# Cross-attention with a routed expert layer: projection arrays stored token-major, and the first block's work issued in another order

### What is the reference?

```python
x = x + xattn(layernorm(x), ctx, mask)   # RMS norms, rope, 4 query heads of 32, one kv head,
                                         # softmax over 128 ctx tokens, output projection
src = layernorm(x)
# feed-forward part: attention ACROSS THE 32 SEQUENCES, for each of the 128 tokens, 16 heads of 8
q, k, v = split(src @ in_proj_w.T + in_proj_b, 3)
scores  = einsum('bhst', q, k) * 8 ** -0.5         # s, t: sequences (32); b: token (128)
y = ln(src + (softmax(scores) @ v) @ out_w.T + out_b)
# top 2 of 8 experts by softmax(y @ gate_w.T + gate_b), weights renormalised
moe = sum_e combine_e * (relu(y @ w1[e].T + b1[e]) @ w2[e].T + b2[e])
return x + ln(y + moe)
```

### Which lines change?

The three arrays become [feature, token, sequence]. `block_a` now writes them, and reads `src_all` for its projections, with a step between the elements; `block_b` reads them in rows without one. In `block_a` the orders of all engines change: the mask products are issued bank by bank in the pass before, as each bank of probabilities has been copied out; attending stands right behind the scores; the turn of the reciprocals moves behind it and to another bank; normalising x and ctx moves to the head of a pass, and the statistics are taken three groups ahead (with a fifth buffer of x). In the last group the reciprocals' broadcast and both projections use separate banks, and VectorE copies out the last k. The filler is written in six DMAs, one in each of the first six passes and ahead of the store of the residual, where there were eight behind it.

```diff
-            k_all = sb("k_all", [P, S, T], ctx=heads)
-            q_all = sb("q_all", [P, S, T], ctx=heads)
-            src_all = sb("src_all", [P, S, T], ctx=heads)
+            k_all = sb("k_all", [P, T, S], ctx=heads)
+            q_all = sb("q_all", [P, T, S], ctx=heads)
+            src_all = sb("src_all", [P, T, S], ctx=heads)
...
-    XR, CR = 4, 3
+    XR, CR = 5, 3
...
+        def ts_of(tensor, g):
+            return tensor[:, :, g * GB:(g + 1) * GB].rearrange("p t s -> p s t")
+
+        def rear_bank(g, last):
+            return last if g + 1 == NG else r0
...
+            load_c(CR)
             for g in range(NG):
-                if g + CR < NG:
-                    load_c(g + CR)
+                if g + CR + 1 < NG:
...
                 if g + XR < NG:
                     load_x(g + XR)
+                if g < 6:
+                    sp.dma_start(xs_blk[g * (XS_BLOCKS // 6):(g + 1) * (XS_BLOCKS // 6)].rearrange("n p x -> p n x"),
+                                 fill[:, :, :].rearrange("p q c -> p (q c)").unsqueeze(1).to_broadcast(
+                                     [P, XS_BLOCKS // 6, 4 * RW])).then_inc(filled, 16)
                 sp.wait_ge(src_sb, g * GB + GB)
                 sp.dma_start(res_g[g], x1[:, g % 2]).then_inc(stored[g % 2], 16)
-                sp.dma_start(xs_blk[g * (XS_BLOCKS // NG):(g + 1) * (XS_BLOCKS // NG)].rearrange("n p x -> p n x"),
-                             fill[:, :, :].rearrange("p q c -> p (q c)").unsqueeze(1).to_broadcast(
-                                 [P, XS_BLOCKS // NG, 4 * RW])).then_inc(filled, 16)
...
-                nc.scalar.activation(rec_t[:, :], f0[0:16, 0:P], ACT.Copy).then_inc(rect_sb, 1)
+                nc.scalar.activation(rec_t[:, :], f1[0:16, P:2 * P], ACT.Copy).then_inc(rect_sb, 1)
...
-                nc.scalar.activation(src_all[:, g * GB:(g + 1) * GB, :], r0[:, :], ACT.Copy).then_inc(rear_sb, 1)
+                nc.scalar.activation(ts_of(src_all, g), r0[:, :].rearrange("p (s t) -> p s t", s=GB), ACT.Copy).then_inc(rear_sb, 1)
...
-                nc.scalar.activation(q_all[:, g * GB:(g + 1) * GB, :], r0[:, :], ACT.Identity,
+                nc.scalar.activation(ts_of(q_all, g), rear_bank(g, f0)[:, :].rearrange("p (s t) -> p s t", s=GB), ACT.Identity,
                                      bias=q_bias[:, 0:1], scale=FD ** -0.5).then_inc(rear_sb, 1)
...
-                nc.scalar.activation(k_all[:, g * GB:(g + 1) * GB, :], r0[:, :], ACT.Identity,
+                nc.scalar.activation(ts_of(k_all, g), r0[:, :].rearrange("p (s t) -> p s t", s=GB), ACT.Identity,
                                      bias=vec[:, V_INB + 1:V_INB + 2]).then_inc(rear_sb, 1)
...
                 if mid:
-                    evac_rec(g - 1)
-                if rear:
-                    evac_src(g - 2)
-                if g == 1:
-                    weights_hi(8, r0)
-                if mid:
                     evac_enc(g - 1)
                 if front:
                     evac_x(g + 1)
                     evac_c(g + 1)
                 if rear:
-                    evac_bq(g - 2)
+                    evac_src(g - 2)
                 if g == 0:
                     weights_hi(2, r0)
                     weights_hi(3, r1)
                 if g == 1:
-                    weights_hi(9, r0)
+                    weights_hi(8, r0)
+                if mid:
+                    evac_rec(g - 1)
                 if head:
                     evac_neg(g)
                 if rear:
+                    evac_bq(g - 2)
+                if 2 <= g <= NG:
                     evac_bk(g - 2)
                 if g == 0:
                     weights_hi(4, r0)
                     weights_hi(5, r1)
                 if g == 1:
-                    weights_hi(10, r0)
+                    weights_hi(9, r0)
...
+                    evac_probs(g, 2)
                     if g == 1:
                         weights_hi(11, r0)
-                    if front:
-                        evac_v(g + 1)
-                    evac_probs(g, 2)
                     evac_probs(g, 3)
+                if front:
+                    evac_v(g + 1)
...
+            def last_back_k():
+                dve.wait_ge(rear_ps, 3 * NG)
+                nc.vector.tensor_scalar(ts_of(k_all, NG - 1), f1[:, :].rearrange("p (s t) -> p s t", s=GB),
+                                        vec[:, V_INB + 1:V_INB + 2], None, ALU.add).then_inc(rear_sb, 1)
...
             nc.vector.tensor_scalar(mask_bf[:, :], mask_u8[:, :], FILL, -FILL, ALU.mult, ALU.add).then_inc(const, 1)
+            stats_in(1)
+            norm_x(1)
             rotate_q(0)
             rotate_k(0)
             nc.vector.tensor_copy(sel_a[:, :, :, :].rearrange("r b h s -> r (b h) s"),
                                   ident[0:16, 0:16].unsqueeze(2).to_broadcast([16, 16, T])).then_inc(const, 1)
             nc.vector.tensor_copy(spread[:, :, :, :].rearrange("r b h d -> r (b h) d"),
                                   ident[0:16, 0:16].unsqueeze(2).to_broadcast([16, 16, HD])).then_inc(const, 1)
-            stats_in(1)
-            norm_x(1)
+            stats_in(2)
 
...
                 head, front, mid = g < NG, g + 1 < NG, 1 <= g <= NG
@@ -565,28 +581,28 @@
                 if g == 0:
                     weights_lo(2, r0)
                     weights_lo(3, r1)
-                if mid:
-                    scale_enc(g - 1)
-                if front:
-                    rotate_q(g + 1)
+                if g + 2 < NG:
+                    norm_x(g + 2)
                 if g == 0:
                     weights_lo(4, r0)
                     weights_lo(5, r1)
+                if front:
+                    rotate_q(g + 1)
                 if mid:
+                    scale_enc(g - 1)
                     residual(g - 1)
-                if front:
-                    rotate_k(g + 1)
                 if g == 0:
                     weights_lo(6, r0)
                     weights_lo(7, r1)
-                if g + 2 < NG:
-                    stats_in(g + 2)
+                if front:
+                    rotate_k(g + 1)
+                if g + 3 < NG:
+                    stats_in(g + 3)
                 if mid:
                     shifts(g - 1)
                 if head:
                     reciprocals(g)
-                if g + 2 < NG:
-                    norm_x(g + 2)
+            last_back_k()
...
             for g in range(NG + 1):
-                if g < NG:
-                    sums(g, 0)
+                if g + 2 < NG:
+                    norm_ctx(g + 2)
                 if g + 1 < NG:
                     rotated(g + 1)
                 if g < NG:
+                    sums(g, 0)
                     sums(g, 1)
                 if g >= 1:
                     rstd_1(g - 1)
-                if g + 2 < NG:
-                    rstd_of_inputs(g + 2)
-                    norm_ctx(g + 2)
+                if g + 3 < NG:
+                    rstd_of_inputs(g + 3)
...
-                if g >= 2:
-                    pe.wait_ge(rect_sb, g - 1)
+                if g >= 1:
+                    pe.wait_ge(k_rdy, 3 * g)
...
+            def mask(g, b):
+                if g >= 1:
+                    pe.wait_ge(pt_sb, 4 * g - 4 + b + 1)
+                rows = slice(b * S, (b + 1) * S)
+                one = b * S + g * GB + b
+                nc.tensor.matmul(ps_s[:, b, :], ident_bf[rows, one:one + 1].to_broadcast([S, T]),
+                                 mask_bf[rows, :].unsqueeze(1).to_broadcast([S, NH, T]), start=True, stop=False,
+                                 skip_group_check=True)
+
             def scores(g):
-                if g >= 1:
-                    pe.wait_ge(pt_sb, 4 * g)
-                for b in range(GB):
-                    rows = slice(b * S, (b + 1) * S)
-                    one = b * S + g * GB + b
-                    nc.tensor.matmul(ps_s[:, b, :], ident_bf[rows, one:one + 1].to_broadcast([S, T]),
-                                     mask_bf[rows, :].unsqueeze(1).to_broadcast([S, NH, T]), start=True, stop=False,
-                                     skip_group_check=True)
                 pe.wait_ge(q_rdy, g + 1)
...
             def turn_rec(g):
                 pe.wait_ge(recs_sb, 2 * g + 2)
-                pe.wait_ge(k_rdy, 3 * min(g + 2, NG))
-                nc.tensor.transpose(f0[0:16, 0:P], row_rec[:, :], ident[:, :]).then_inc(rect_ps, 1)
+                pe.wait_ge(mt_sb, min(g + 3, NG))
+                if g + 2 >= NG:
+                    pe.wait_ge(v_sb, NG)
+                nc.tensor.transpose(f1[0:16, P:2 * P], row_rec[:, :], ident[:, :]).then_inc(rect_ps, 1)
...
-                if g >= 1:
+                if 1 <= g < NG - 1:
                     pe.wait_ge(rear_sb, 3 * g)
+                if g + 1 == NG:
+                    pe.wait_ge(k_rdy, 3 * NG)
                 for b in range(GB):
-                    mm = nc.tensor.matmul(r0[:, b * T:(b + 1) * T], spread[:, b, :, :], rec_t[:, :], start=True, stop=True)
```

(92 more changed lines are left out.)

### What did one profiled run look like?

One profiled execution on the slowest core, in us unless ns is written; L12 is line 12 of the kernel. 1 busy time (PEld: TensorE's weight loads), 2 busy tenths in 40 slices (PEclk: granted clock), 3 DMA queues, 4 the chain that ended last, 5 costly groups with the idle time before them and its releaser, 6 DMA issues.

```text
span 685.8 us, 15988 instructions
## 1 busy us (share of the span) xinstructions
PE 498.1 (73%) x6397; PEld 403.9 (59%) x6397; DVE 290.3 (42%) x1009; ACT 294.7 (43%) x495; POOL 266.0 (39%) x272
## 2 busy tenths in 40 slices
PE   3678897778854878798888878408999999994000
PEld 2557565556531656677666757307999999993000
DVE  3876655765222215424533554421222222232993
ACT  1256454444424555645545462004454544441231
POOL 1255433554201000325133244541565656565353
PEclk9899988999765769858756896557999999997555
DMA  7800996334445000111120111254567676751452
GB/s 219 240 2 27 377 371 206 119 105 157 174 173 202 5 2 2 42 56 33 34 64 17 49 53 41 63 187 121 159 195 242 195 233 194 232 164 26 145 137 61
DMA packets 67965, 87.92 MB, mean 128 GB/s; under 512 B 9165, under 2 KB 40600, under 8 KB 67892
## 3 DMA queue, kind: packets, MB, share of 16 engines
q1 hardware_dynamic: 61412, 77.93, 35.9%
q0 software_dynamic: 4992, 8.54, 3.8%
q10 hardware_dynamic: 1488, 0.43, 0.3%
HBM read 44.18 MB, written 42.94 MB: 127 GB/s over the span
## 4 chain that ended last, share of the span: by engine, by line
PE 43%; ACT 7%; issue 7%; POOL 5%; DMA 2%; DVE 2%; SPq 0%; POOLq 0%; ACTq 0%
PE bank L1770 12%; PE bank L1606 5%; ACT k_bd L1121 4%; PE bank_s L1589 3%; PE bank_s L1628 3%; POOL sorted_rows L1530 2%; PE bank L1669 2%; PE bank L1646 2%; PE bank_s L1759 2%; PE bank_s L1761 2%; PE bank_s L1760 2%; PE bank L1759 2%; PE bank_s L1747 2%; PE bank L1761 2%; PE bank L1760 2%
## 5 line engine op out<-in xcount | busy, mean ns | idle before, releaser
L1549 POOL DMA_INDIRECT expert_rows<-ex,k_bd x92 | 90.9, 988 | 83.5 <-DVE ex L1441 61.6
L1770 PE MATMUL bank<-k_bd,k_all 128*128 128x128 f32 x736 | 85.9, 275 | 0.0
L1770 PEld LDWEIGHTS bank<-k_bd,k_all 128*128 128x128 f32 x736 | 84.1, 192 | 0.1
L1530 POOL DMA_INDIRECT sorted_rows<-x_row,dest x64 | 64.5, 1008 | 32.5 <-issue 17.0
L1207 ACT ACTIVATE k_all<-bank_s,k_bd 128x512 f32<-128x512 f32 x46 | 31.7, 689 | 80.9 <-PE bank_s L1761 80.8
L1519 POOL TENSOR_TENSOR rstd<-var,neg_half 128x4 f32<-128x4 f32 x8 | 8.5, 1057 | 131.2 <-DVE var L1309 131.2
L1606 PE MATMUL bank<-wv_m,src_all 128*32 128x128 f32 x1024 | 50.3, 342 | 12.0 <-ACT v_bd L1128 6.8
L1434 DVE TENSOR_TENSOR x_lo<-bank_s,x_hi 128x512 fp32r<-128x512 f32 x23 | 15.9, 692 | 88.5 <-ACT x_hi L1199 88.5
L1606 PEld LDWEIGHTS bank<-wv_m,src_all 128*32 128x32 f32 x1024 | 41.3, 209 | 19.5 <-ACT v_bd L1128 10.9
L622 POOL TENSOR_TENSOR tree<-ex_a 128x512 f32<-128x512 f32 x16 | 20.2, 1265 | 72.7 <-ACT ex_a L311 72.7
L1274 DVE TENSOR_REDUCE neg_max<-bank_s 128x16 f32<-128x512 f32 x32 | 20.7, 706 | 62.9 <-PE bank_s L1589 62.8
(11 more groups left out here) (218 smaller groups left out, 1143.5 us busy)
## 6 DMA issues: line engine op xcount, KB each, us to landing
sorted_rows<-fill SPq DMA_DIRECT2D x8, 2376.0 KB, 9.5
wr<-wtab_r SPq DMA_DIRECT2D x23, 512.0 KB, 5.1
k_bd<-wtab_f SPq DMA_DIRECT2D x23, 322.0 KB, 5.5
k_bd<-sorted_rows SPq DMA_DIRECT2D x23, 264.0 KB, 2.8
residuals<-x SPq DMA_DIRECT2D x8, 512.0 KB, 3.0
q_all<-expert_rows SPq DMA_DIRECT2D x8, 512.0 KB, 4.1
x_t<-in_x SPq DMA_DIRECT2D x8, 256.0 KB, 3.3
c_t<-in_ctx SPq DMA_DIRECT2D x8, 256.0 KB, 7.6
```

The lines of the kernel that those rows point to most:

```text
L1530: nc.gpsimd.indirect_dma_start(xs[:, :], bass.IndirectOffsetOnAxis(dest[:, c, k, q:q + 1], 0), x_row[:, k, c * NQ + q, :], None).then_inc( ...
L1549: nc.gpsimd.indirect_dma_start(y_all[:, :], bass.IndirectOffsetOnAxis(xt[:, j % XB, q, D:D + 1].bitcast(U32), 0), y_sb[:, j % 2, q, :], No ...
L1770: mm = nc.tensor.matmul(bank[:, q * D:(q + 1) * D], hid[:, j % 2, f, q * P:(q + 1) * P], wf[:, j % WB, f * P:(f + 1) * P], start=(f == 0 a ...
```

### What were the times without the change?

| | us |
|---|---|
| median of 3 runs | 688.76 (686.04 to 691.22) |
| the profiled execution's own time | 687.61 |
| its span in the profile | 685.8 |

### What did the forecast say?

The prediction took TensorE to set the first two parts, the first block's groups and the attention over sequences, with waits on other engines and low clocks. Sum: 688.76 - 20 - 8 - 5 + 4, about 660 us; range 640 to 680.

### Did it help?

New time over old: 0.9313, so faster.

The changed kernel takes 642.63 us (median of 4 runs, 639.57 to 645.67) beside 689.99 us for the kernel before (4 runs, 686.04 to 694.09): a ratio of 0.9313, 95% interval 0.9236 to 0.939. The profiled execution took 640.81 us, its span is 638.9 us. The gain is 47 us; 660 us had been forecast, with a range down to 640.

The account below looks back on a forecast made before the run.

Parts of the forecast that it names:

- the second block gives 20 us: Attention over sequences: 12 us from waits in eight units, 2 us from four starting copies, 6 us from clock and loads.
- the wait: Attention over sequences: TensorE's 1.80 us wait behind two copies in every odd unit; about 1.5 us in eight units, 12 us.
- the clock and the loads: Attention over sequences: matmul records faster after shorter waits, and stationary loads without a step; 6 us gained together, an estimate.
- the forecast of 0.65 us for the copy: Attention over sequences: the copy into k_bd, read in rows, takes about 0.65 us instead of 1397 ns.
- the first block's new order gives 8 us in the groups and 5 at the end: First block: 8 us from moved turns of reciprocals and x; 5 us from side-by-side projections, earlier broadcast, no trailing filler.
- other waits would take most of the place: First block groups: other waits replace most of the 16.0 and 11.3 us of removed waits, leaving 8 us gained.
- the stepped stores and reads cost 4 us: First block: 24 copies and 16 projections step 128 bytes; half a microsecond more for some ten on the path, 4 us.
- The rival: Both blocks: stepped work costs 25 us, new order gains nothing, second block gives 14 us; about 700 us; chance slower 0.04.

### Why the prediction held in its range, and where its terms were wrong

The forecast was 660 us, with 640 to 680 as the range; measured were 642.6. The direction and the place (TensorE waiting behind ScalarE's copies into `k_bd`) were right. Three of its terms were too small: the gain of the second block, less than half of what was measured; the gain of the first block's new order, three quarters; and what the layout costs there, a quarter. That the sum still fell within the range is in part luck, since the last two misses nearly cancel.

**The main cause of the gain: ScalarE's pair of key copies stands between the maxima and the fold in 14 of the 16 units, and TensorE, waiting behind it, then also runs at a lower clock.** (The pair are two copies into the block-diagonal `k_bd`; the fold is TensorE's matmul that adds the negated maxima to the scores.) The new layout lets ScalarE read the keys in rows, and a pair takes 1.32 us instead of 2.24 to 3.07, and the second block 200.9 us instead of 246.0. With the layout kept and each copy done twice, so that a pair takes about 2.6 us again, the block took 236.9 us and the kernel 675.66 instead of 642.63: 36 of the block's 45 us came back without any access with a step. Of these 36 us TensorE stood idle for 12.4, nearly all of it the wait before the fold; for the other 23.6 it was busy longer with the same work, at a granted clock of 0.73 instead of 0.83.

**The other 9 us fit TensorE's own loads with a step.** Before the change, the block took 246.0 us, and with the doubled copies 236.9, with about the same wait before the fold (14.2 and 15.5 us) and clock (0.72 and 0.73). A group of 32 records that load `src_all` took 1.31 to 1.37 us with the step and 1.08 without, both at a granted clock of 1.00. The block has 32 such groups: some 8 us, an estimate from these rows. No run changed these loads and nothing else. With `src_all` alone put back to the old layout the block grew by 29 us, so the 36 and the 9 are not shares that would add up in any order: a longer pair of copies and longer loads both end in the low clock.

**Step "the second block gives 20 us": right in mechanism, mis-sized by more than half (45.1 us measured).** The prediction priced the wait well (12 us, and the waits before the fold fell by 11.5), though it saw the pair before the fold in every odd unit only, eight in all, where it stands there in 14 of the 16. It gave 6 us together to the clock and the loads, and that is the term that failed: in the kernel with the doubled copies, what followed the wait was worth 23.6 us. The same 64 matmul records took 1.37 us at the higher of the clock's two levels (1.2 and 2.4 GHz) and 2.03 us at the lower, after the engine had waited 1.80 us for the fold and 0.45 us for the exponentials. The two stretches of the kernel before, with the granted clock third from the end:

```profile
309.90:311.30 1.40, 1.40 (x69) 1.26 (x69) 1.40 (x7) 1.40 (x2) 0.00 (x0) 1.00 0.00 0
320.38:322.40 2.02, 2.02 (x69) 1.63 (x72) 0.00 (x0) 1.00 (x2) 1.41 (x3) 0.50 0.13 40
```

In the kernel with the doubled copies this comes, in the mean of the 16 units, to 0.8 us of idle time and 1.5 us of longer work. The forecast had seen the 0.66 us on one instruction group, and did not carry it over to the groups behind it.

**What it did not see: a load with a step slows other engines.** The mean copy of 1397 ns was read as the price of its own step. With `q_all` and `src_all` alone token-major (stored [feature, token, sequence]) the copy, still with its step, took 1131 to 1247 ns; with `k_all` alone token-major it took 704 to 1717 ns. The step was worth 0.47 us, and up to a microsecond more came from the stepped loads that TensorE made at the same time. So the forecast of 0.65 us for the copy came out (0.71) only because all three arrays changed together; with `k_all` alone its mean was 1.10 us. In this block `k_all` alone gained 19 us (13 to 25), the other two 21 us, and all three 43.7 us. With either part left, the pair still took 1.7 to 2.3 us; with `q_all` and `src_all` alone the block's granted clock was 0.77, beside 0.81 with all three.

The Trainium skill, page "SBUF — State Buffer", section "Door 1: The DMA port swizzle", says that SBUF has lines of 16 bytes, that two hits on a line are needed for full speed, and that each step to a new line pays; that is every element here. With that, the traces agree for ScalarE: with steps of 512 bytes the copy took at least 1131 ns instead of 704, and with steps of 128 bytes the store of `src_all` 1030 ns instead of 597. For TensorE they agree at the high clock, where the projection's record took 1074 ns instead of 595, and not at the low one, where it took 1222 ns with and without the step.

**Step "the first block's new order gives 8 us in the groups and 5 at the end": too small.** With the orders alone the block went from 218.3 to 200.8 us, 17.5 us. From the last reciprocal to the end of the block it took 28.0 us before and 22.0 us with the orders alone, so the end was sized about right (6.0), and the groups gave the rest, 11.5 us. The step that failed is that other waits would take most of the place of the 27.3 us of waits for the reciprocals and for x: in the whole block TensorE stood idle for 40.1 us instead of 60.1. The orders, the banks and the filler's DMAs changed together in that run, and none of them was tried apart.

**Step "the stepped stores and reads cost 4 us": mis-sized, 15.7 us measured** (216.5 less 200.8; with the old orders 11.7). It counted half a microsecond for some ten operations, which would be 5 us. With `src_all` alone put back to the old layout, q and k still stored with a step, the block fell from 216.5 to 198.0 us. The 32 records of the two projections took 32.0 us with the step, and 23.1 with the orders alone: 8.9 us, on the engine that sets this block. At the high clock such a record takes 1074 ns instead of 595; at the low one it takes 1222 ns either way. The rest of TensorE's longer busy time (173.7 us instead of 160.7) is in other instructions, at a granted clock of 0.87 instead of 0.89. The copy of `src_all` itself, slower by 0.43 us in each of eight groups, was put back in the same run and was not tried apart. `k_all` alone token-major left the block at 217.9 us: no cost of its stores with a step shows there.

The two misses in the first block cancel each other: a gain of 17.5 us and a cost of 15.7, 1.8 us in sum where 9 had been forecast. The miss in the second block, 25 us, is what brings the time to the edge of the range. The rival, in which the stepped work costs 25 us, the new order gains nothing and the second block gives back only 14 us, was wrong on all three: the layout cost 11.7 to 18.5 us in the first block, the new order gained 17.5, and the second block 45.1.

### What carries over to other kernels?

A short operation of another engine on TensorE's path can have a second price, the low clock after it (here 1.5 us a unit beside 0.8 us of idle time); take it from rows at both clocks over all groups that follow, not over the next one alone. Look at the minimum and the maximum of a slow access as well as at its mean: what lies far above the minimum may be slowed by another engine's access beside it. A layout moves the step and doesn't take it away: count the operations on both sides that then carry it, weigh those on the engine that sets the stage, and consider a layout for each array by itself.

### What did the runs show of the hardware?

- TensorE's stationary loads with a step of 512 bytes slow ScalarE and VectorE: a copy with no step took up to 1722 ns beside such a load and 722 ns at most without it (the same instruction in the kernel with `src_all` put back to the old layout and in the kernel after). A pair of copies grew by 0.97 us beside a group of loads that lasted 1.12 us. On VectorE the normalising of the rows went from 503 ns at most to 1376. The page "SBUF — State Buffer" of the Trainium skill, section "Who interferes with whom", says that ScalarE and TensorE never wait on another engine; here the measurement differs for ScalarE (1722 ns instead of at most 722), and it decides. Which part of the memory they share was not tried.
- A moving operand with a step of 128 bytes costs a projection's record 1033 ns at least instead of 592 at the high clock (1016 with the old orders), but at the low one, with a granted clock of 0.50, it took 1222 ns in both layouts. So there the step cost nothing.
